# A hardware loop, one residual add and a later input load in the attention phase of a transformer kernel

## The chip, the cores and the metric

The kernel runs on one core of a Trainium2 chip. The metric is the device time of one execution in microseconds (us). A core has five engines with an instruction stream each: TensorE (PE in the profile, its weight loads as PEld), VectorE (DVE), ScalarE (ACT), GpSimd (POOL) and SyncE (SP). They order their work by semaphores. Here SP does no arithmetic; it issues DMA transfers, which 16 DMA engines carry out.

## The reference, cut to what matters

The input is 16 sequences of 512 tokens with 256 features, all float32. Four layers follow each other: attention, a mixture of experts, a chunked attention with a running state, and the mixture of experts again. The change touches the first of them only:

```python
x = x + _L0_attn_a_ref(_layernorm(x, axis=-1), w_qkv, b_qkv, w_out, b_out)
# 16 heads of 16; heads 0 to 3 look at all earlier keys, heads 4 to 15 at the last 64
scores = einsum('bhqd,bhkd->bhqk', q, k) * HEAD_DIM ** (-0.5)
w = softmax(where(mask, -inf, scores)); ctx = einsum('bhqk,bhkd->bhqd', w, v)
return ctx @ w_out + b_out
```

## The kernel before, in words

`phase_a` computes that layer for one sequence after the other, as a pipeline over iterations s = -2 to 16. In iteration s the engines do four things side by side: the end of sequence s-1 (`tail`), scores, softmax and context of sequence s (`core`), projections and row maxima of sequence s+1 (`front`), and the layer norm of sequence s+2 (`ahead`). An iteration has 20 slots, the unit of scores of one block of keys for some heads; each engine walks over the slots in an order that the code writes out, and does in each slot what the tables at lines 163 to 186 and 275 to 278 put there. There is no scheduler.

Every engine has its own `body`, called by `iterations` (line 289), which is a Python loop: all 19 iterations are written out, and each wait compares with a constant. SP has a Python loop of its own (line 407).

The data moves like this. The input of a sequence is loaded to `a_xin` (one of two buffers, 512 KB; line 302). VectorE takes `BATCH_NORM_STATS2` of it in slot 12 (line 554), then the variance, which ScalarE's `log_variance` (line 491) waits for, and normalises in slot 15 (line 587). TensorE transposes and projects in slots 0 to 4 of the next iteration. Queries and keys go to HBM twice and come back in another layout: in bfloat16 (`store_half`, `load_half`) for the row maxima, and as two float32 parts (`store_parts`, `load_parts`) for the exact scores. TensorE multiplies for the maxima into three banks of `a_FB`, VectorE reduces them to `a_mx` (line 626), TensorE transposes these, VectorE writes `a_mTg` (global heads, slot 12) and `a_mTl` (local heads, slot 19), and `m_rows` copies them to the last row of `a_qs`. Scores go to `a_S`, ScalarE exponentiates to `a_pt` (line 504), GpSimd sets the masked ones to zero (`select`, lines 420 and 427), and TensorE multiplies with V into `a_PV` two slots later (line 762).

GpSimd also adds the output bias to the input (`residual`, line 437): `a_xres` = `a_xin` + `bo` for sequence s+1, in four adds of 128x256 after the selects of slots 12, 14, 16 and 18. Its buffer is that of sequence s-1, so the first add waits for the store of that one to `x_after_a` (line 389). VectorE adds the projection of the context to it (line 653), and SP stores it.

SP's order in an iteration is that of its `body` (line 369). All its DMAs go to one hardware queue:

```python
load(s + 2, par)                          # 374
store_half(s + 1, 0), store_half(s + 1, 1), load_half(s + 1, 0), load_half(s + 1, 1)
load_parts(s, 1)
store_parts(s + 1, 0), store_parts(s + 1, 1)
# store of x_after_a of sequence s - 1      389
load_parts(s + 1, 0), m_rows(s + 1, 0), clear(s + 1), m_rows(s + 1, 1)
```

`clear` fills with zeros a part of a table that a later layer uses.

Of the kernel before, what the change touches and what calls it, by code (L numbers as in the profile page):

```python
# [29 lines left out]
def in_register(eng, value):  # L30

    return value if isinstance(value, int) else eng.to_reg(value)
# [117 lines left out]
def phase_a(nc, x_in, x_out, slots, w_qkv, b_qkv, w_out, b_out, nseq):  # L150
# [37 lines left out]
    with ExitStack() as ctx:  # L188
# [84 lines left out]


        STAT_SLOT, VAR_SLOT, LOG_SLOT, GUESS_SLOT, ROOT_SLOT, NORM_SLOT = 12, 12, 13, 14, 15, 15
        RES_SLOT = (12, 14, 16, 18)
        WEIGHTS_SLOT = 17
        HALF_AT = (1, 2)
        NREADY = 11
# [7 lines left out]
        with nc.Block() as block:  # L287

            def iterations(eng, body):

                for s in range(-2, nseq + 1):
                    body(s, s % 2, s >= 1, 0 <= s < nseq, -1 <= s < nseq - 1, s < nseq - 2)

            @block.sync
            def _(sp):
                def load(s, par):
                    rows = seq_rows(sp, x_in, s)
                    read, loaded = in_register(sp, ev(s - 2, 1, 0)), in_register(sp, 16 * s)
                    at_least(sp, ln_done, read)
                    at_least(sp, res_ready, in_register(sp, ev(s - 2, TB, TB - 1)))  # L300
                    at_least(sp, x_loaded, loaded)
                    sp.dma_start(xin[:, par], rows).then_inc(x_loaded, 16)

# [65 lines left out]
                def body(s, par, tail, core, front):  # L369
                    if tail:  # L370

                        rows = seq_rows(sp, x_out, s - 1)
                        summed, stored = in_register(sp, ev(s - 1, NTAIL, NTAIL - 1)), in_register(sp, 16 * (s - 1))
                    if 2 <= s + 2 < nseq:
                        load(s + 2, par)
                    if front:
                        store_half(s + 1, 0)
                        store_half(s + 1, 1)
                        load_half(s + 1, 0)
                        load_half(s + 1, 1)  # L380
                    if core:
                        load_parts(s, 1)
                    if front:
                        store_parts(s + 1, 0)
                        store_parts(s + 1, 1)
                    if tail:
                        at_least(sp, t_dve, summed)
                        at_least(sp, x_stored, stored)
                        sp.dma_start(rows, xres[:, 1 - par]).then_inc(x_stored, 16)
                    if front:  # L390
                        load_parts(s + 1, 0)
                        m_rows(s + 1, 0)
                        clear(s + 1)
                        m_rows(s + 1, 1)
# [18 lines left out]
            def _(pool):  # L413
# [16 lines left out]
                                                      channel_multiplier=1)  # L430
                    ins.then_inc(p_done, 1)

                def residual(s, par, b):
                    if b == 0:
                        at_least(pool, x_loaded, 16 * (s + 1))
                        at_least(pool, x_stored, 16 * (s - 1))
                    nc.gpsimd.tensor_tensor(xres[:, par, b, :], xin[:, par, b, :], bo[:], ALU.add).then_inc(res_ready, 1)

                def body(s, par, tail, core, front, ahead):
                    for u in range(NU):  # L440
                        if core:
                            select(s, u)
                        if front and u in RES_SLOT:
                            residual(s + 1, 1 - par, RES_SLOT.index(u))

                nc.gpsimd.memset(zeros[:], 0.0).then_inc(zeroed, 1)
                nc.gpsimd.memset(ident[:], 0.0).then_inc(w_ready, 1)
# [102 lines left out]
            def _(dve):  # L550
# [84 lines left out]
                def tail_use(s, par, i):  # L635
                    kind, k = TAIL[i]
                    if kind == "C":
                        at_least(dve, ch_done, ev(s, 2, k))
                        nc.vector.tensor_tensor(cl[:, k, :], TL[:], ch[:, k, :].bitcast(F32), ALU.subtract
                                                ).then_inc(t_dve, 1)  # L640
                        return
                    at_least(dve, t_done, ev(s, NTAIL, i))
                    if kind == "N":
                        v = TL[:].rearrange("p (b h c) -> p b h c", b=TB, h=4)
                        nc.vector.reciprocal(rden[:], v[:, :, :, DH]).then_inc(r_done, 1)

                        dve.wait_ge(r_done, ev(s, 4, k))
                        nc.vector.tensor_tensor(ctxn[:, :, 4 * k:4 * k + 4, :], v[:, :, :, 0:DH],
                                                rden[:].unsqueeze(3).to_broadcast([P, TB, 4, DH]),
                                                ALU.mult).then_inc(t_dve, 1)  # L650
                    else:
                        at_least(dve, res_ready, ev(s, TB, TB - 1))
                        nc.vector.tensor_tensor(xres[:, par, 2 * k:2 * k + 2, :],
                                                TL[:].rearrange("p (b h) -> p b h", b=2),
                                                xres[:, par, 2 * k:2 * k + 2, :], ALU.add).then_inc(t_dve, 1)
# [2236 lines left out]
```

## Time and profile before

| | us |
|---|---|
| median of 3 runs (lowest, highest) | 3023.85 (3022.15, 3024.25) |
| the profiled execution | 3024.25 |
| its span in the trace | 3022.5 |
| TensorE busy | 2662.5 (88%) |
| VectorE busy | 1985.1 (66%) |
| GpSimd busy | 1429.7 (47%) |
| ScalarE busy | 1377.0 (46%) |

`phase_a` takes the first 922 us of the span. The mean granted clock of TensorE in the profiled execution is 0.952 of full speed, and 0.98 in those 922 us.

How to read the rows further down: a row of the timeline has its start, its length, the engine, the line and the operation, output before input, how often it came in a row, and in square brackets the idle time of the engine before it with what ended it. A row of waits has the engine and line that waited, what it waited for, the time in all, the number of times and the longest. "SPq" is an issue of SP; "to landing" is the time from a DMA's issue to its completion. "ACTq" or "PEldq" rows are instructions that the sequencer of that engine does itself.

### The profile page before, as it was taken

Reading aid. Unit: us, or ns where it says so; the run is one execution under the profiler, and the core shown is the slowest. Engines: PE = TensorE matmul, PEld = TensorE weight load, DVE = VectorE, ACT = ScalarE, POOL = GpSimd, SP = SyncE. Lnnn points to the kernel's source line nnn. Section 1 sums busy time; section 2 is a strip of 40 time slices with the busy share of each in tenths; the row PEclk is TensorE's granted clock in tenths of the full one; section 3 lists DMA queues with packets and bytes.
Section 4 is the critical chain, followed back from the end, with each engine's and each line's share of the span. In section 5 each row is a group of like instructions: output and inputs, shape, how many; then the busy total and the mean of one; then the engine's idle time right before and its main releaser. Section 6 shows DMA issues by size and latency. Waiting matters only on the chain. (4 is left out here: it accounts for less than half of the span.)

```text
span 3022.5 us, 54573 instructions
## 1 busy us (share of the span) xinstructions
PE 2662.5 (88%) x17328; PEld 2092.1 (69%) x17344; DVE 1985.1 (66%) x4975; ACT 1377.0 (46%) x2778; POOL 1429.7 (47%) x1651
## 2 busy tenths in 40 slices
PE   4888889898886888989979999999999949999983
PEld 3556656565554677879968777778777739888872
DVE  7676766767645777665656677767768455566654
ACT  1344444444442345557754343343333327666651
POOL 2343343434340724467225424667664526555556
PEclk9999999999997989999989999999999969999997
DMA  6886877868664556679852222333332449888884
GB/s 191 187 223 158 204 184 173 220 158 205 171 155 143 205 179 219 209 263 334 280 190 84 70 76 76 120 121 123 116 115 90 168 149 317 277 307 302 303 270 147
DMA packets 274999, 565.31 MB, mean 187 GB/s; under 512 B 37152, under 2 KB 144800, under 8 KB 273696
## 3 DMA queue, kind: packets, MB, share of 16 engines
q1 hardware_dynamic: 225568, 427.55, 47.2%
q0 software_dynamic: 49152, 134.28, 13.5%
q8 instruction: 145, 2.38, 0.3%
q14 instruction: 134, 1.10, 0.1%
HBM read 275.96 MB, written 285.21 MB: 186 GB/s over the span
## 5 line engine op out<-in xcount | busy, mean ns | idle before, releaser
L504 ACT ACTIVATE a_pt<-a_S 128x384 f32<-128x384 f32 (+3 forms) x640 | 255.0, 451 | 384.2 <-PE a_S L749 384.1
L420 POOL TENSOR_SCALAR_AFFINE_SELECT a_pt<-a_pt 128x512 f32<-128x512 f32 (+1 forms) x320 | 177.8, 556 | 486.9 <-ACT a_pt L504 486.7
L1020 POOL DMA_INDIRECT slots<-f_xn,k_picks x256 | 260.6, 1018 | 247.4 <-PE f_Z L1528 96.4
L1803 POOL DMA_INDIRECT k_yg<-made,k_picks x224 | 223.2, 996 | 254.7 <-PE b_Y L2316 138.2
L2598 POOL DMA_INDIRECT f_yg<-made,k_picks x256 | 255.5, 998 | 171.0 <-PE f_Z L2791 99.7
L626 DVE TENSOR_REDUCE a_mx<-a_FB 128x2 f32<-128x384 f32 (+4 forms) x512 | 274.8, 589 | 42.7 <-PE a_FB L727 30.3
L724 PE MATMUL a_FB<-a_kb,a_qb 128*128 128x192 bf16 (+4 forms) x1008 | 199.1, 262 | 59.4 <-DVE a_mx L626 31.2
L1817 POOL DMA_INDIRECT slots<-b_staged,k_picks x160 | 163.1, 1019 | 104.6 <-issue 39.6
L762 PE MATMUL a_PV<-a_pt,a_vv 128*32 128x192 f32 (+4 forms) x2048 | 192.3, 357 | 14.2 <-POOL a_pt L427 13.7
L724 PEld LDWEIGHTS a_FB<-a_kb,a_qb 128*128 128x128 bf16 x1024 | 101.7, 100 | 124.7 <-DVE a_mx L626 58.6
L749 PE MATMUL a_S<-a_qs,a_ks 97*128 97x384 f32 (+3 forms) x640 | 176.0, 356 | 1.9 <-ACT a_pt L504 1.2
L2723 DVE SCALAR_TENSOR_TENSOR f_cb<-f_yg,k_wall,f_cb 128x256 f32<-128x256 f32 x256 | 124.1, 485 | 81.1 <-DMA f_yg<-made,k_picks 73.9
L2643 ACT COPY f_wt<-f_wexp 128x512 f32 x240 | 147.3, 620 | 58.0 <-issue 30.9
L1135 ACT COPY f_wt<-f_wexp 128x512 f32 x252 | 155.2, 620 | 39.5 <-issue 33.8
L1528 PE MATMUL f_Z<-f_xe,f_wt 128*128 128x128 f32 x1344 | 169.0, 280 | 0.0
L1528 PEld LDWEIGHTS f_Z<-f_xe,f_wt 128*128 128x128 f32 x1344 | 162.1, 197 | 0.1
L1538 PE MATMUL f_Y<-f_wt,f_ge 128*128 128x256 f32 x672 | 161.2, 383 | 0.9 <-DVE f_ye L1405 0.9
L2791 PE MATMUL f_Z<-f_xe,f_wt 128*128 128x128 f32 x1280 | 157.2, 276 | 0.0
L2801 PE MATMUL f_Y<-f_wt,f_ge 128*128 128x256 f32 x640 | 152.1, 381 | 4.4 <-DVE f_ye L2714 4.4
L2418 PE MATMUL b_PV<-b_st,b_v 128*128 128x512 f32 (+3 forms) x512 | 151.2, 439 | 0.9 <-ACT b_st L1936 0.9
L2791 PEld LDWEIGHTS f_Z<-f_xe,f_wt 128*128 128x128 f32 x1280 | 150.5, 193 | 0.2
L730 PE MATMUL a_FB<-a_mask_l,a_identb 128*128 128x192 bf16 (+1 forms) x768 | 141.2, 246 | 0.0
(395 smaller groups left out, 6876.6 us busy)
## 6 DMA issues: line engine op xcount, KB each, us to landing
f_xg<-slots SPq DMA_DIRECT2D x164, 512.0 KB, 6.1
made<-f_ye SPq DMA_DIRECT2D x164, 512.0 KB, 3.8
slots<-a_zeros SPq DMA_DIRECT2D x16, 2560.0 KB, 12.8
a_ks<-a_k_parts SPq DMA_DIRECT2D x96, 256.0 KB, 6.1
a_qs<-a_q_parts SPq DMA_DIRECT2D x192, 128.0 KB, 7.8
a_xin<-in_x SPq DMA_DIRECT2D x16, 512.0 KB, 3.9
a_k_parts<-a_kh SPq DMA_DIRECT2D x32, 256.0 KB, 10.4
a_k_parts<-a_kl SPq DMA_DIRECT2D x32, 256.0 KB, 10.6
```

What stands on the lines that cost most here:

```text
L420: ins = nc.gpsimd.affine_select(out=v[:, :, 0:P], in_=v[:, :, 0:P], compare_op=ALU.is_ge, fill=0.0, base=0, pattern=[[0, nh], [1, P]], cha ...
L504: nc.scalar.activation(pt[:, u % 4, b * w:(b + 1) * w], S[:, s_bank[2 * u + b], 0:w], ACT.Exp, scale=DH ** -0.5).then_inc(e_done, 1)
L626: nc.vector.tensor_reduce(mx[:, heads[0]:heads[0] + nh, qb], src[:, 0:nh * n].rearrange("p (h c) -> p h c", c=n), AX.X, ALU.max).then_inc( ...
L724: pe.matmul(o, qb16[:, h, qb * P:(qb + 1) * P], kb16[:, h, k0:k0 + n], start=True, stop=(h < GLOBAL))
L749: ins = pe.matmul(S[:, s_bank[i], 0:nh * n], ks[0:ONES + 1, h // 2, kb * P:(kb + 1) * P], qs[0:ONES + 1, h:h + nh, kb * P:kb * P + n], sta ...
L762: ins = pe.matmul(PV[r:r + VW, kb * P:kb * P + n], vv[:, par, kb, h, :], pt[:, u % 4, j * n:(j + 1) * n], start=(kb == 0), stop=(kb == TB ...
L1020: nc.gpsimd.indirect_dma_start(out=slots[GROUP1[s]][:, :], out_offset=bass.IndirectOffsetOnAxis(ap=picks[:, i:i + 1], axis=0), in_=xn[:, s ...
L1528: ins = pe.matmul(Z[:, b * P:(b + 1) * P], wt[:, v % WT, b, k * P:(k + 1) * P], xe[:, v % 2, k, b * P:(b + 1) * P], start=(k == 0), stop=( ...
L1803: nc.gpsimd.indirect_dma_start(out=yg[:, b, k, :], out_offset=None, in_=made[GROUP1[s]][:, :], in_offset=bass.IndirectOffsetOnAxis(ap=rout ...
L1817: nc.gpsimd.indirect_dma_start(out=slots[s // BATCH][:, :], out_offset=bass.IndirectOffsetOnAxis(ap=picks[:, j:j + 1], axis=0), in_=src[:, ...
L2598: nc.gpsimd.indirect_dma_start(out=yg[:, b, k, :], out_offset=None, in_=made[s // BATCH][:, :], in_offset=bass.IndirectOffsetOnAxis(ap=pic ...
L2791: ins = pe.matmul(Z[:, b * P:(b + 1) * P], wt[:, v % WT, b, k * P:(k + 1) * P], xe[:, v % 2, k, b * P:(b + 1) * P], start=(k == 0), stop=( ...
```

## The change

It has three parts, all in `phase_a`.

1. `iterations` becomes a hardware loop for the middle iterations. Iterations -2, -1, 0 and 13 to 16 are still written out; 1 to 12 are six passes of `Fori` over a body of two iterations, on TensorE, VectorE, ScalarE and GpSimd. SP's own Python loop stays.
2. The four adds of `residual` become one of 128x1024 after the select of slot 16. `res_ready` then counts one per sequence instead of four.
3. SP's `load(s + 2)` moves from the head of the iteration to behind `store_parts(s + 1, 1)`.

```diff
-        RES_SLOT = (12, 14, 16, 18)
+        RES_SLOT = 16
@@
             def iterations(eng, body):
-                for s in range(-2, nseq + 1):
-                    body(s, s % 2, s >= 1, 0 <= s < nseq, -1 <= s < nseq - 1, s < nseq - 2)
+                body(-2, 0, False, False, False, True)
+                body(-1, 1, False, False, True, True)
+                body(0, 0, False, True, True, True)
+                with eng.Fori(1, nseq - 3, 2) as r:
+                    body(r, 1, True, True, True, True)
+                    body(r + 1, 0, True, True, True, True)
+                body(nseq - 3, 1, True, True, True, True)
+                body(nseq - 2, 0, True, True, True, False)
+                body(nseq - 1, 1, True, True, False, False)
+                body(nseq, 0, True, False, False, False)
@@ def load
                     at_least(sp, ln_done, read)
-                    at_least(sp, res_ready, in_register(sp, ev(s - 2, TB, TB - 1)))
+                    at_least(sp, res_ready, read)
@@ SP's body
-                    if 2 <= s + 2 < nseq:
-                        load(s + 2, par)
                     if front:
                         store_half(s + 1, 0)
...
                         store_parts(s + 1, 0)
                         store_parts(s + 1, 1)
+                    if 2 <= s + 2 < nseq:
+                        load(s + 2, par)
                     if tail:
@@ GpSimd
-                def residual(s, par, b):
-                    if b == 0:
-                        at_least(pool, x_loaded, 16 * (s + 1))
-                        at_least(pool, x_stored, 16 * (s - 1))
-                    nc.gpsimd.tensor_tensor(xres[:, par, b, :], xin[:, par, b, :], bo[:], ALU.add).then_inc(res_ready, 1)
+                def residual(s, par):
+                    at_least(pool, x_loaded, 16 * (s + 1))
+                    at_least(pool, x_stored, 16 * (s - 1))
+                    nc.gpsimd.tensor_tensor(xres[:, par], xin[:, par],
+                                            bo[:].unsqueeze(1).to_broadcast([P, TB, H]),
+                                            ALU.add).then_inc(res_ready, 1)
@@ VectorE
-                        at_least(dve, res_ready, ev(s, TB, TB - 1))
+                        at_least(dve, res_ready, ev(s, 1, 0))
```

SP, before, from the end of `store_parts(s + 1, 1)` to the first half stores of the next iteration (`a_xin<-in_x` is the load, `slots<-a_zeros` is `clear`):

```order
L339 DMA a_q_parts<-a_qh 128x512
L339 DMA a_q_parts<-a_ql 128x512
L389 DMA x_after_a<-a_xres 128x4x256
L349 DMA a_ks<-a_k_parts 32x4x512 x3
L355 DMA a_qs<-a_q_parts 16x4x512 x6
L313 DMA a_qs<-a_mTg 1x4x512
L363 DMA slots<-a_zeros 640x1x1024
L313 DMA a_qs<-a_mTl 1x12x512
L302 DMA a_xin<-in_x 128x4x256
L320 DMA a_q_half<-a_q 128x512
```

SP, of the changed kernel, the same place (its line numbers are 8 higher):

```order
L347 DMA a_q_parts<-a_qh 128x512
L347 DMA a_q_parts<-a_ql 128x512
L310 DMA a_xin<-in_x 128x4x256
L397 DMA x_after_a<-a_xres 128x4x256
L357 DMA a_ks<-a_k_parts 32x4x512 x3
L363 DMA a_qs<-a_q_parts 16x4x512 x6
L321 DMA a_qs<-a_mTg 1x4x512
L371 DMA slots<-a_zeros 640x1x1024
L321 DMA a_qs<-a_mTl 1x12x512
L328 DMA a_q_half<-a_q 128x512
```

The load has moved from the last place of an iteration's row (it opened the next iteration) to right behind the stores of the parts, ahead of the store of `x_after_a`; the load that stands there is that of the sequence which VectorE's slot 12 of the same iteration reads.

GpSimd, before, from the selects of slot 15 to that of slot 19 (`a_pt<-a_pt` are the selects):

```order
L420 AFFINE_SELECT a_pt<-a_pt 128x512
L427 AFFINE_SELECT a_pt<-a_pt 128x4x64
L420 AFFINE_SELECT a_pt<-a_pt 128x4x128
L427 AFFINE_SELECT a_pt<-a_pt 128x4x128
L437 TENSOR_TENSOR a_xres<-a_xin,a_bo 128x256
L420 AFFINE_SELECT a_pt<-a_pt 128x4x128
L427 AFFINE_SELECT a_pt<-a_pt 128x4x128
L420 AFFINE_SELECT a_pt<-a_pt 128x4x128
L427 AFFINE_SELECT a_pt<-a_pt 128x4x128
L437 TENSOR_TENSOR a_xres<-a_xin,a_bo 128x256
L420 AFFINE_SELECT a_pt<-a_pt 128x512
```

GpSimd, of the changed kernel, the same place in the loop's body, as far as slot 17:

```order
L428 AFFINE_SELECT a_pt<-a_pt 128x512
L32 REGISTER_ALU
L435 AFFINE_SELECT a_pt<-a_pt 128x4x64
L32 REGISTER_ALU
L428 AFFINE_SELECT a_pt<-a_pt 128x4x128
L32 REGISTER_ALU
L435 AFFINE_SELECT a_pt<-a_pt 128x4x128
L27 ISA
L27 REGISTER_ALU
L444 TENSOR_TENSOR a_xres<-a_xin,a_bo 128x1024
L32 REGISTER_ALU
L428 AFFINE_SELECT a_pt<-a_pt 128x4x128
```

One add of four times the size stands where the third quarter stood, and register operations (`REGISTER_ALU`, and `ISA` for several in one) stand ahead of the waits.

TensorE, of the changed kernel, at the end of the loop's body and behind it (slot 19 with the last maxima, then slot 0 of iteration 13):

```order
L27 REGISTER_ALU
L733 MATMUL a_FB<-a_kb,a_qb 128x192
L739 MATMUL a_FB<-a_mask_l,a_identb 128x192
L733 MATMUL a_FB<-a_kb,a_qb 128x192
L739 MATMUL a_FB<-a_mask_l,a_identb 128x192
L27 REGISTER_ALU x2
L744 MATMUL a_FB<-a_ident,a_mx 12x128 x4
L294 REGISTER_ALU
L294 COMPARE_AND_BRANCH
L758 MATMUL a_S<-a_qs,a_ks 128x512 x2
L771 MATMUL a_PV<-a_pt,a_vv 32x192 x4
```

The matmuls are those of before in the same order; what is new between them are the register operations and, at the end of a pass, the branch back.

## Rows read from the trace of the kernel before

**Rows 1.** Stretches: start:end, length, busy time of the engines, clock, DMA share, GB/s.
```profile
0.00:922.00 922.00, 781.52 (x6512) 527.03 (x6528) 608.60 (x1268) 367.67 (x867) 346.72 (x592) 0.98 0.72 183
```

**Rows 2.** The load's line, L302: duration ns, first and last start, landing.
```profile
L302 SPq DMA_DIRECT2D a_xin<-in_x x14: 427/432/1258, 70.0 to 767.2; - x14
...
DMA to landing us min/median/max: 3.6/3.9/13.4
```

**Rows 3.** Waits in the first 922 us: in all, times, longest.
```profile
ACT a_lnv L491 <- DVE a_var L568: 68.5, 16, 18.3
...
POOL a_xres L437 <- DMA x_after_a<-a_xres: 47.0, 14, 4.0
PEld a_PV L762 <- issue: 45.0, 170, 0.4
...
PE a_FB L724 <- DVE a_mTg L633: 20.6, 15, 2.3
...
PE a_PV L762 <- POOL a_pt L427: 13.7, 20, 2.0
```

**Rows 4.** Timeline of SP's issues in one sequence.
```profile
411.99 0.37 SPq L339 DMA_DIRECT2D a_k_parts<-a_kh  x1
...
415.27 0.45 SPq L339 DMA_DIRECT2D a_q_parts<-a_ql  x1
416.11 0.37 SPq L389 DMA_DIRECT2D x_after_a<-a_xres  x1
...
446.54 0.43 SPq L302 DMA_DIRECT2D a_xin<-in_x  x1
```

**Rows 5.** Landings of the last two part stores, then of the `x_after_a` store.
```profile
DMA to landing us min/median/max: 11.8/12.3/12.8
...
DMA to landing us min/median/max: 13.3/13.3/13.3
```

**Rows 6.** Timeline of SP early on: the zero fills and the first load.
```profile
56.25 0.62 SPq L363 DMA_DIRECT2D slots<-a_zeros  x1
56.91 0.64 SPq L366 DMA_DIRECT2D slots<-a_zeros  x1
...
70.03 1.26 SPq L302 DMA_DIRECT2D a_xin<-in_x  x1
```

**Rows 7.** Timeline of VectorE around slot 12 of the same sequence.
```profile
422.19 2.21 DVE L626 TENSOR_REDUCE a_mx<-a_FB 128x1 f32<-128x512 f32 x4
424.31 1.39 DVE L554 BATCH_NORM_STATS2 a_stats<-a_xin 128x6 f32<-128x256 f32 x4
...
426.75 0.68 DVE L633 TENSOR_SCALAR a_mTg<-a_FB 4x512 fp32r<-4x512 f32 x1
```

**Rows 8.** Timeline of TensorE, slots 12 to 15.
```profile
427.49 0.26 PE L724 MATMUL a_FB<-a_kb,a_qb 128*128 128x192 bf16 x1 [1.29 <-DVE a_mTg L633]
...
431.69 0.53 PE L762 MATMUL a_PV<-a_pt,a_vv 128*32 128x192 f32 x8 [0.74 <-POOL a_pt L427]
...
436.17 0.26 PE L724 MATMUL a_FB<-a_kb,a_qb 128*128 128x192 bf16 x1 [1.42 <-DVE a_mx L626]
```

**Rows 9.** Timeline of GpSimd, the first and third add, and the select of slot 17.
```profile
429.56 0.72 POOL L437 TENSOR_TENSOR a_xres<-a_xin,a_bo 128x256 f32<-128x256 f32 x1 [3.44 <-DMA x_after_a<-a_xres]
...
436.23 0.72 POOL L437 TENSOR_TENSOR a_xres<-a_xin,a_bo 128x256 f32<-128x256 f32 x1
438.58 0.63 POOL L420 TENSOR_SCALAR_AFFINE_SELECT a_pt<-a_pt 128x512 f32<-128x512 f32 x1 [1.63 <-ACT a_pt L504]
```

**Rows 10.** Sequencers' own instructions, ns min/median/max: register operation, wait, branch.
```profile
L2643 ACTq FUSED_REGOPS  x240: 37/37/37, 2459.0 to 2913.1; - x120
...
L27 PEldq EVENT_SEMAPHORE  x1559: 51/51/1152, 24.0 to 2417.2; - x195
...
L287 SPq COMPARE_BRANCH  x1: 38/38/38, 922.4 to 922.4; - x1
```

**Rows 11.** Instruction queue (packets, MB, share); landings of the half stores (L320).
```profile
q8 instruction: 145, 2.38, 0.3%
...
DMA to landing us min/median/max: 1.7/1.8/6.6
```

More of the change, by code:

```diff
@@ L442, in body @@
                             select(s, u)
-                        if front and u in RES_SLOT:
-                            residual(s + 1, 1 - par, RES_SLOT.index(u))
+                        if front and u == RES_SLOT:
+                            residual(s + 1, 1 - par)
                 nc.gpsimd.memset(zeros[:], 0.0).then_inc(zeroed, 1)
```

## The prediction, on record before the changed kernel was run

> **What bounds the kernel now.** I read the views in this order: the busy times by stage, the waits of the first stage, SP's issues through one sequence with their landings, and then VectorE, TensorE and GpSimd in time around slot 12 of that sequence.
>
> The diff touches `phase_a` alone, which is the first 922 us of a span of 3022.5 us. TensorE is busy 781.5 us of them [rows 1]. Sequences follow each other every 53.6 us (14 loads of `a_xin` start from 70.0 to 767.2 us, so 697.2/13 [rows 2]). The chain of waits of the page lies in the last stage and says nothing on this one, so the waits of the first 922 us count: TensorE stands 20.6 us in 15 waits for VectorE's `a_mTg`, 13.7 us for GpSimd's masks; ScalarE stands 68.5 us for VectorE's variance, GpSimd 47.0 us in 14 waits for the store of `x_after_a` [rows 3]. The reader should see that VectorE's work of slots 12 and 13 (statistics, variance, `a_mTg`) releases both TensorE and ScalarE: nothing there is to spare.
>
> **The load, moved in SP's order.** Before, `load(s+2)` is issued first in iteration s: at 446.54 us in the iteration that starts near 445 us, while the DMA engines have nothing else, and half of all loads land within 3.9 us [rows 2, 4]. After, it stands behind the eight `store_parts` DMAs of 256 KB. SP issues those from 411.99 to 415.27 us in the sequence shown, and the store of `x_after_a` at 416.11 [rows 4]; the load goes between the two, at about 415.7 us.
>
> When does it land there? The last two stores of parts need 11.8 and 12.8 us, so the last lands at 415.27 + 12.8 = 428.1. The `x_after_a` store, also 512 KB, needs 13.3 us and lands at 416.11 + 13.3 = 429.4, i.e. 1.3 us after it [rows 5]. Transfers of this queue thus land in the order of issue. A load does so too: the one issued at 70.03 us behind the zero fills of 56.25 and 56.91 us is the slowest of all, 13.4 us against 3.9 [rows 2, 6]. So I put the load where the store now lands: 429.4 us. The store lands 1 to 2 us later.
>
> Who needs it? `BATCH_NORM_STATS2` of sequence s+2, slot 12 of VectorE, started at 424.31 us [rows 7]. It has a wait for `x_loaded` in front of it, which is now met some 27 us ahead (446.5 + 3.9 against 424.3 + 53.6). After the change VectorE stands there for 429.4 - 424.3 = 5.1 us. Queued behind it on VectorE are the variance, `a_mTg` (426.75) and the reduces of slots 12 to 19. TensorE waits for `a_mTg` already, 1.29 us to 427.49 [rows 7, 8], so it has no slack to give: its next matmuls start 5.1 us later. ScalarE, in order too, holds its exponentials behind `log_variance`, which waits for the same variance.
>
> Is this sequence a usual one? GpSimd's wait for the store is 3.44 us here and 47.0/14 = 3.36 on average [rows 3, 9], so landings lie 0.1 us earlier on average: 5.0 us a sequence. The load is issued in 14 iterations (s = 0 to 13): 14 x 5.0 = 70 us. Bounds: if VectorE could catch up in slots 12 to 19, it could at best use the idle time in which it and TensorE now wait there, 0.74 + 1.42 = 2.2 us [rows 8], leaving 14 x 2.8 = 39 us. If the read from HBM moved at half the store's rate, it would land 1.3 us later, 88 us. If transfers did not land in order, the load would be there after 3.9 us and cost 0. I take 70.
>
> **The residual, four adds made one.** Four adds of 128x256 at slots 12, 14, 16, 18 (0.72 us each [rows 9]) become one of 128x1024 at slot 16: 4 x 0.72 = 2.9 us, the same work; a cheaper start is worth 0.1 us at most. What goes is the 3.44 us for which GpSimd stands before the first add: at slot 16 (436.23) the store has landed even when it lands 2 us later. TensorE gave 0.74 us for that wait, at 431.69; but behind it, at 436.17, it waits 1.42 us for VectorE's reduces, which do not depend on GpSimd, and would wait 2.16 instead [rows 8]. So what is late next is VectorE, and I count 0. Bounds: -0.9 us a sequence (13.7/15 [rows 3]) if all of it paid, and +0.7 if the 2.9 us in one piece delayed `select(17)`: it starts at 438.58 after 1.63 us of idle time, and 436.23 + 2.9 = 439.1 is 0.5 us later, with two slots to its use. 0 is nearer to both.
>
> **The Python loop made a hardware loop.** On TensorE, VectorE, ScalarE and GpSimd, iterations 1 to 12 now run as six passes of a body of two. SP is still written out. Waits in the body compare with registers, so register operations come in: in TensorE's body 218 `REGISTER_ALU` and 24 `ISA` for two sequences, 121 each; the engine's 88 separate waits per sequence become 66. VectorE has 133 register operations per pass, ScalarE 153, GpSimd 69. No row shows one on TensorE. On ScalarE a fused pair takes 37 ns, and a wait of TensorE's sequencer 51 [rows 10]. With 51 ns all exposed: (121 - 22) x 51 = 5.0 us a sequence, 61 us in twelve. With all of it under matmuls in flight: 0. TensorE executes 88 waits a sequence today, 4.5 us, and yet no wait of its matmuls is laid to issue: those behind which it stands name other engines [rows 3]. That puts it near the lower end; I take 0.5 us a sequence, 6 us. The other three have far fewer operations than time.
>
> At the end of a pass `COMPARE_AND_BRANCH` goes back, five times. A branch itself takes 38 ns [rows 10]. TensorE's body is about 1,750 instructions with its weight loads, so its head is no longer at hand. Instructions arrive in blocks: 145 took 0.3% of 16 engines' 3022.5 us, 1.0 us each, and the smallest transfers land in 1.7 us [rows 11]. I take 2.5 us per return, 12.5 us in all, since the last instruction of the body (`mT`, four transposes) leaves TensorE's queue nearly empty. Bounds: 0.2 us in all (the branch alone) and 5 x 12.8 = 64 us, if a block waited like a store of parts.
> The Trainium skill says in "Runtime: NRT & Kernel Launch", section Instruction fetch mechanics, that prefetch is sequential and a taken branch out of the current window stalls for a DMA fetch. No run here shows a taken backward branch. By that rule the 12.5 us stand; by the 38 ns row alone the sum would be 12 us lower, and the sign the same.
>
> **The sum**, against the profiled execution (3024.25 us, 1.75 above its span and 0.4 above the median of the runs shown): 3024.25 + 70 + 0 + 6 + 12.5 = 3112.75. I predict 3112 us. The later phases are the same instructions.
>
> **The rivals.**
> 1. VectorE catches up part of the stall. For it: TensorE is ahead by up to three banks of PSUM when VectorE stops. Against: the wait for `a_mTg` is one of those already there, and all that follows it starts from the same state, only later. 3024 + 39 + 18 = 3081 us, or 3063 if the loop costs nothing too.
> 2. The loop is dear: each return costs what a queued transfer does, and register operations stand in the open. For it: `issue` is named before TensorE's weight loads for `a_PV` 170 times, 45.0 us [rows 3]. Against: matmuls cover them today. 3024 + 70 + 64 + 18 = 3176 us.
> 3. The load does not queue behind the stores and lands in time (by 419.6 us); only the loop is left. Against: rows 5 and 6. 3024 + 18 = 3042 us, or 3031 with GpSimd's wait paid.
> 4. Faster than before: GpSimd's wait for the store is what decides, its removal pays 0.9 us in each of 14 sequences, the load lands ahead of 424.3 and branches are free. The price is 12 us: 3012 us. It decides only if the load lands within 8.6 us of its issue, where everything behind that position now takes 12 to 13.
>
> **How the numbers follow.** Forecast 63%, with its own range from 3085 to 3145 (stall 4.4 to 6.3 us, loop 5 to 35 us); rival 1 12%, rival 2 12%, rival 3 8%, rival 4 5%. From 3060 to 3155 lie the forecast, rival 1 and a part of rival 2: eight in ten. A change under 0.2% (6 us) can't be told from none; faster than that is rival 4 (5%), within it the cheapest end of rival 3 (3%), the rest is slower, 92%.
>
> **What would show it.** `BATCH_NORM_STATS2` gets an idle time of about 5 us with the DMA `a_xin<-in_x` named, 14 times, some 70 us in all; the load's median landing goes from 3.9 to 13 us or more. The wait of GpSimd's residual for `x_after_a` is gone. Sequences come every 58 to 60 us, and the later phases keep their lengths. A stretch of 2 to 3 us without matmuls before slot 0 of every second sequence shows the return. The prediction is wrong if VectorE has no wait at slot 12, if TensorE's added idle time there is under 3 us a sequence, or if the register operations open gaps in every slot.

## The result, and the profile of the changed kernel

The changed kernel takes 3108.05 us (median of 4 runs, 3103.61 to 3119.7), the kernel before 3024.05 us beside it: a ratio of 1.0282 with a 95% interval of [1.0252, 1.0311], 84 us slower. The prediction said 3112 us. Its total holds. Its term for the residual (0) and the one for the loop's returns (12.5) do not, as the experiments show, and the errors cancel.

The profiled execution took 3117.4 us with a span of 3115.7. Its first phase as one stretch, beside [rows 1] (start:end, length, busy time of TensorE, its weight loads, VectorE, ScalarE and GpSimd, granted clock, DMA share, GB/s):

```profile
0.00:1012.80 1012.80, 810.69 (x6528) 548.01 (x6528) 589.51 (x1268) 368.71 (x867) 341.46 (x544) 0.92 0.65 166
```

The first phase ends with the last store of `x_after_a`. SP issues of that store, of the kernel before and of the changed one (duration ns, first and last start):

```profile
L389 SPq DMA_DIRECT2D x_after_a<-a_xres x16: 370/384/467, 149.3 to 919.5; - x16
```
```profile
L397 SPq DMA_DIRECT2D x_after_a<-a_xres x16: 376/3606/5662, 155.5 to 1012.8; - x16
```

So the phase grew from 919.5 to 1012.8 us, by 93.3. What follows took 3022.5 - 919.5 = 2103.0 us before and 3115.7 - 1012.8 = 2102.9 after: nothing. (The profiled execution is 9 us above the median of the runs, so the phase's 93.3 us stand beside 84 of the time.) The waits of the first phase of the changed kernel (in all, times, longest), to be laid beside [rows 3]:

```profile
ACT a_lnv L500 <- DVE a_var L577: 146.6, 16, 19.9
...
PE a_FB L733 <- DVE a_mTg L642: 96.8, 15, 7.8
DVE a_stats L563 <- DMA a_xin<-in_x: 79.9, 14, 9.8
...
PE a_S L758 <- DMA a_qs<-a_mTl: 17.6, 5, 3.7
PE a_FB L733 <- DVE a_mx L635: 17.1, 45, 1.7
...
PE a_FB L701 <- DVE a_xl L613: 11.9, 14, 2.3
```
```profile
PE a_PV L771 <- POOL a_pt L435: 2.6, 6, 0.6
```

In the kernel before, the waits for `a_mx` and `a_xl` were:

```profile
PE a_FB L724 <- DVE a_mx L626: 31.2, 44, 2.1
...
PE a_FB L692 <- DVE a_xl L604: 15.4, 16, 2.3
```

TensorE's account of the phase, each entry after minus before:

| entry | before | after | difference |
|---|---|---|---|
| wait for `a_mTg` | 20.6 | 96.8 | +76.2 |
| wait in front of slot 0 (`a_S`), five times | 0 | 17.6 | +17.6 |
| wait for `a_mx` in front of `a_kb,a_qb` | 31.2 | 17.1 | -14.1 |
| wait of `a_PV` for the masks | 13.7 | 2.6 | -11.1 |
| wait for `a_xl` | 15.4 | 11.9 | -3.5 |
| busy | 781.5 | 810.7 | +29.2 |
| sum | | | +94.3 |

The sum is 1 us from the 93.3 us of the phase. The reader should see that the largest new wait is not the whole account: TensorE got 29 us of its old waits back and was busy 29 us longer with the same matmuls.

The stall in time. SP's queue (its last row takes 3.46 us, where the median was 0.38 before: SP itself stood there), then VectorE, then TensorE, all of the changed kernel in one sequence:

```profile
581.49 0.44 SPq L347 DMA_DIRECT2D a_q_parts<-a_ql  x1
582.04 0.55 SPq L310 DMA_DIRECT2D a_xin<-in_x  x1
582.69 3.46 SPq L397 DMA_DIRECT2D x_after_a<-a_xres  x1
```
```profile
595.31 1.41 DVE L563 BATCH_NORM_STATS2 a_stats<-a_xin 128x6 f32<-128x256 f32 x4 [5.10 <-DMA a_xin<-in_x]
...
597.66 0.68 DVE L642 TENSOR_SCALAR a_mTg<-a_FB 4x512 fp32r<-4x512 f32 x1
```
```profile
598.40 0.34 PE L733 MATMUL a_FB<-a_kb,a_qb 128*128 128x192 bf16 x1 [6.39 <-DVE a_mTg L642]
```

```profile
L310 SPq DMA_DIRECT2D a_xin<-in_x x14: 383/396/552, 93.3 to 886.8; - x14
...
DMA to landing us min/median/max: 11.5/13.1/15.5
```

The last fence is the load's line over the phase, beside [rows 2]. The load is issued at 582.04, right behind the last store of parts, and `BATCH_NORM_STATS2` starts at 595.31, 13.3 us later; TensorE gets its matmuls 3.1 us after that. The wait of [rows 8], 1.29 us, has become 6.39.

### The profile page after: what moved, and what is told of

Its sections match the earlier page's. It is cut to its first block and busy times, and to the rows that moved or that the text cites. A ratio compares the mean times of both kernels' runs of the same rounds, so it can differ in the third digit from the quotient of the medians.

```text
span 3115.7 us, 57509 instructions
## 1 busy us (share of the span) xinstructions
PE 2696.4 (87%) x17344; PEld 2115.6 (68%) x17344; DVE 1967.0 (63%) x4975; ACT 1379.1 (44%) x2778; POOL 1425.7 (46%) x1603
## 3 DMA queue, kind: packets, MB, share of 16 engines
q0 software_dynamic: 49152, 134.28, 13.1%
## 5 line engine op out<-in xcount | busy, mean ns | idle before, releaser
L733 PE MATMUL a_FB<-a_kb,a_qb 128*128 128x192 bf16 (+4 forms) x1024 | 215.2, 275 | 121.0 <-DVE a_mTg L642 96.8
L758 PE MATMUL a_S<-a_qs,a_ks 97*128 97x384 f32 (+3 forms) x640 | 186.3, 374 | 20.7 <-DMA a_qs<-a_mTl 17.6
L2652 ACT COPY f_wt<-f_wexp 128x512 f32 x240 | 147.1, 620 | 56.2 <-issue 29.1
L739 PE MATMUL a_FB<-a_mask_l,a_identb 128*128 128x192 bf16 (+1 forms) x768 | 153.3, 262 | 0.0
```

The lines of the kernel that those rows point to most:

```text
L733: pe.matmul(o, qb16[:, h, qb * P:(qb + 1) * P], kb16[:, h, k0:k0 + n], start=True, stop=(h < GLOBAL))
L758: ins = pe.matmul(S[:, s_bank[i], 0:nh * n], ks[0:ONES + 1, h // 2, kb * P:(kb + 1) * P], qs[0:ONES + 1, h:h + nh, kb * P:kb * P + n], sta ...
```

## The experiments

All were run beside the kernel before, whose medians were 3024.87, 3025.86 and 3024.4 us in the three groups. In the diffs "..." stands for lines left out.

### The load alone

```diff
-                    if 2 <= s + 2 < nseq:
-                        load(s + 2, par)
                     if front:
                         store_half(s + 1, 0)
...
                         store_parts(s + 1, 1)
+                    if 2 <= s + 2 < nseq:
+                        load(s + 2, par)
```

> The kernel before with one edit: SP's load(s + 2) behind store_parts(s + 1, 1); everything written out, four residual adds. Theory (stall plus clock): VectorE stands 5.0 to 5.7 us before BATCH_NORM_STATS2 in each of 14 sequences, 70 to 80 us in all; TensorE's added idle time is about 20 us less, since its waits of 0.74 us for GpSimd and 1.42 us for VectorE behind that place go, and about 25 us of lower clock come on top (matmul pitch of L724/L730 doubled for some 6 us after each stall). Sum +70 to +78 us, 3094 to 3102 us. Rival (the loop is the larger part of the 84 us): +30 to +45 us, 3054 to 3069 us.

Measured: 3099.24 us, ratio 1.0259 [1.0212, 1.0306], 74 us slower. Its first phase as a stretch, and the waits in it:

```profile
0.00:1001.40 1001.40, 803.91 (x6528) 547.28 (x6528) 601.16 (x1268) 367.91 (x867) 348.09 (x592) 0.93 0.66 168
```
```profile
PE a_FB L724 <- DVE a_mTg L633: 98.3, 15, 7.8
...
DVE a_stats L554 <- DMA a_xin<-in_x: 75.9, 14, 9.7
...
PE a_FB L724 <- DVE a_mx L626: 24.0, 42, 1.9
...
PE a_PV L762 <- POOL a_pt L427: 4.2, 7, 1.6
```

VectorE stalls 75.9 us and the time grows by 74. The load is the greater part of the change. The theory's account holds too: beside the late `a_mTg`, TensorE's waits for `a_mx` and the masks fell by 16.7 us (7.2 and 9.5), and its busy time rose by 22.4, from 781.5 to 803.9, at a lower granted clock. But the wait of `a_PV` for the masks fell from 13.7 to 4.2 us though no add of GpSimd was touched: behind a stall of VectorE, GpSimd catches up.

### The residual alone

```diff
-        RES_SLOT = (12, 14, 16, 18)
+        RES_SLOT = 16
...
+                    nc.gpsimd.tensor_tensor(xres[:, par], xin[:, par],
+                                            bo[:].unsqueeze(1).to_broadcast([P, TB, H]),
+                                            ALU.add).then_inc(res_ready, 1)
```

> The kernel before with one edit: one residual add of 128x1024 at slot 16 instead of four. Theory: GpSimd's 47.0 us of waiting for the store go, and with them TensorE's 13.7 us of waiting for masks; its wait for VectorE's reduces grows by as much (1.42 to 2.16 us a sequence), so 0, 3018 to 3027 us. Rival: the wait is worth its own 0.9 us a sequence, 3024 - 12 = 3012 us. Second rival: 2.9 us of GpSimd in one piece delay select(17) and TensorE: +5 to +10 us.

Measured: 2996.95 us, ratio 0.9916 [0.9886, 0.9945]: 28 us faster, where my sum had 0. The stretch of its first phase:

```profile
0.00:900.10 900.10, 776.20 (x6528) 521.42 (x6528) 594.23 (x1268) 367.24 (x867) 340.74 (x544) 0.99 0.74 187
```
```profile
PE a_FB L725 <- DVE a_mx L627: 27.6, 46, 1.3
...
PE a_PV L763 <- POOL a_pt L427: 2.6, 6, 0.6
```

The phase is 919.5 - 900.1 = 19.4 us shorter, of which TensorE's wait for the masks gives 11.1, that for `a_mx` 3.6 and its busy time 781.5 - 776.2 = 5.3. VectorE is busy 594.2 us instead of 608.6 [rows 1], with the same 1268 instructions. The other 8 us of the span lie in the later phases, whose instructions are the same; the table further down comes back to them.

### The loop alone

```diff
-                for s in range(-2, nseq + 1):
-                    body(s, s % 2, s >= 1, 0 <= s < nseq, -1 <= s < nseq - 1, s < nseq - 2)
+                flat(-2, 1)
+                with eng.Fori(1, nseq - 3, 2) as r:
+                    for j in range(2):
+                        body(r + j if j else r, (1 + j) % 2, True, True, True, True)
+                flat(nseq - 3, nseq + 1)
```

> The kernel before with one edit: iterations 1 to 12 as six passes of a hardware loop on TensorE, VectorE, ScalarE and GpSimd. Theory: five returns of 3.2 to 3.7 us at the start of iterations 3, 5, 7, 9 and 11, 17 us, and register operations at 0 to 0.3 us a sequence: +17 to +22 us with what the clock adds after each return, 3041 to 3046 us. Rival (register operations in the open): +40 us or more, spread over all slots. Rival (the 3.5 us at those starts are a late copy of a_mTl, a consequence of the later load, not of the loop): +0 to +4 us, no idle time at those starts.

Measured: 3046.93 us, ratio 1.0073 [1.0053, 1.0093], 22 us slower; the phase ends at 948.6 us, 29.1 later. TensorE in time at a return, and its waits:

```profile
460.61 1.22 PE L756 MATMUL a_S<-a_qs,a_ks 97*128 97x512 f32 x2 [3.55 <-DMA a_qs<-a_mTl]
```
```profile
PE a_FB L731 <- DVE a_mx L633: 34.8, 41, 2.7
...
PE a_S L756 <- DMA a_qs<-a_mTl: 16.7, 5, 3.6
```

TensorE stands 3.3 us at each of five returns. The DMA named is not their cause: in the kernel before, `a_S` of slot 0 starts with no wait at 444.67, ahead of SP's issue of that DMA at 445.65:

```profile
444.67 0.71 PE L749 MATMUL a_S<-a_qs,a_ks 97*128 97x512 f32 x2
```
```profile
445.65 0.77 SPq L313 DMA_DIRECT2D a_qs<-a_mTl  x1
```

What does stand in these waits is a transfer of code. The DMA view of the stretch 457.1 to 460.6 us, the wait above, has one packet of 16 KB on the queue that carries instructions:

```profile
q8 instruction: 1, 0.02, 2.4%
```

It starts at 457.54 us, 0.5 us after TensorE's last matmul has ended, and takes 1.3 us. The same holds at all seventeen returns of the traces (five each here, in the changed kernel and in the kernel with only TensorE in the loop, two with four sequences in a pass): one such packet starts 0.4 to 1.0 us into the wait and takes 0.9 to 1.5 us. What fills the rest of the 3.2 to 3.7 us isn't shown.

The sequences between two returns have as much idle time on TensorE as before, 5.7 to 6.0 us by adding the idle times of its matmuls, so its register operations open no gap.

### The load between the two stores of parts

```diff
                         store_parts(s + 1, 0)
+                    if 2 <= s + 2 < nseq:
+                        load(s + 2, par)
+                    if front:
                         store_parts(s + 1, 1)
```

> The kernel before with one edit: SP's load(s + 2) between store_parts(s + 1, 0) and store_parts(s + 1, 1), so 1 MB less stands before it in the queue. Theory (transfers of the queue land in order of issue): it lands about 2.6 us earlier than in e1_load, VectorE stands 2.0 to 2.8 us before BATCH_NORM_STATS2, 14 times, 28 to 39 us; of that 1.5 to 2.2 us a sequence are absorbed, and the clock does not fall: +5 to +20 us, 3029 to 3044 us. Rival (landing does not depend on the place in the queue behind the first stores): as e1_load, within 5 us of it.

Measured: 3054.41 us, ratio 1.0108 [1.0062, 1.0155], 30 us slower. `BATCH_NORM_STATS2` waits 35.5 us in 14, as the queue order has it; but the loss is 30 and not the 5 to 20 I gave:

```profile
PE a_FB L725 <- DVE a_mTg L634: 50.3, 15, 4.3
```

TensorE's wait grew by 29.7 us, by nearly as much as VectorE stalls. A short stall is hardly absorbed either: 30 us of 35.5.

### Matmuls that fill the wait

```diff
+                    if kind == "m" and FRONT[j][0] == "mT" and 1 <= s < nseq - 1:
+                        pe.wait_ge(t_dve, ev(s - 1, NTAIL, 0))
+                        for _ in range(WARM):
+                            pe.matmul(TL[:], wh[:, 0, 0:P], wh[:, 0, 0:SEQ], start=True, stop=True)
                     at_least(pe, f_dve, ev(sj, NF, j))
```

The changed kernel's granted clock around the stall of the sequence above is 0.62 of full speed, between the levels of 1.2 and 2.4 GHz, after 6.4 us of idle time, then 1.00 again:

```profile
577.00:587.00 10.00, 10.00 (x92) 6.44 (x91) 7.06 (x12) 4.64 (x13) 4.32 (x8) 1.00 1.05 175
587.00:598.40 11.40, 4.65 (x55) 3.14 (x52) 5.79 (x20) 1.60 (x5) 2.47 (x5) 0.92 1.07 350
598.40:604.80 6.40, 6.40 (x51) 4.80 (x52) 4.31 (x11) 2.46 (x7) 2.82 (x5) 0.62 1.04 325
604.80:609.00 4.20, 3.67 (x43) 2.36 (x41) 4.04 (x11) 1.18 (x3) 3.03 (x5) 1.00 0.65 263
```

> The load is moved as in e1_load (3099 us), and in iterations 1 to 14 TensorE runs 22 extra 128x512 matmuls of the weights into the accumulator TL, whose results are overwritten unused, just ahead of its wait for the reciprocal root a_mTg. The reciprocal root still comes some 6 us late. Theory (clock): after a wait of over 6 us TensorE's granted clock falls to 0.62 and its next rows run at half pitch, which is the part of the loss that my sum lacked, 25 to 29 us of the phase. With the extra matmuls the granted clock stays at 1.00 behind the wait, the wait in front of the a_FB rows shrinks to 1 to 2 us, and the time is 3070 to 3082 us. Rival (the clock is beside the point: the loss is the wait itself and VectorE being late): 3094 to 3104 us, with the same periods of 58 to 60 us. Rival (the extra matmuls overhang the wait or take power from the rest): above 3105 us.

Measured: 3102.64 us, ratio 1.0242 [1.0221, 1.0263]; the load alone has 1.0259. The first rival's number. The phase and its waits:

```profile
0.00:998.10 998.10, 859.82 (x6820) 588.86 (x6836) 610.20 (x1268) 368.43 (x867) 348.81 (x592) 0.97 0.65 169
```
```profile
PE a_FB L729 <- DVE a_mx L627: 37.5, 38, 2.7
...
PE a_FB L729 <- DVE a_mTg L634: 22.4, 15, 3.9
```
```profile
L705 PE MATMUL a_TL<-a_wh 128*128 128x512 f32 x308 | 74.1, 395 | 0.0
```

The mean clock rises from the 0.93 of the load alone to 0.97, and TensorE's own work falls from its 803.9 us to 859.8 - 74.1 = 785.7, near the 781.5 of before. But the wait for `a_mx` rises from the 24.0 us of the load alone to 37.5. One short spell of lower clock is left (0.56 from 597 to 600 us, after a wait of 2.05 us). So of 18 us that TensorE's own work got shorter, 14 came back as waiting for VectorE, which is late there anyhow, and the end moved by 3 us. The lower clock is seen; a loss of its own beside the late VectorE does not show, within the few us that the intervals leave.

### Only TensorE in the loop

The edit is that of the loop alone, with the straight code kept for every engine but TensorE.

> Only TensorE's instruction stream goes into the loop over two sequences; the other four engines keep their straight code. Theory: the 22 us of e3_loop are TensorE's, five loop returns of 3.4 us in front of slot 0 (17 us) and register operations ahead of its waits (5 us), so this kernel takes 3042 to 3049 us, with five waits of 3.2 to 3.7 us in front of a_S. Rival (another engine's return is what TensorE waits for, or the registers of the others): 3024 to 3034 us, and the five waits of over 3 us are gone or under 1 us.

Measured: 3050.13 us, ratio 1.0076 [1.006, 1.0092], 1 us above the range of my theory and far from the rival.

```profile
PE a_S L758 <- DMA a_qs<-a_mTl: 17.5, 5, 3.7
```

The loop's cost is TensorE's alone.

### Four sequences in a pass

```diff
-                with eng.Fori(1, nseq - 3, 2) as r:
-                    for j in range(2):
+                with eng.Fori(1, nseq - 3, 4) as r:
+                    for j in range(4):
```

> All engines loop, but the body holds four sequences instead of two, so the loop returns twice and not five times; twelve sequences still take their counts from registers. Theory (the loss of e3_loop is 3.4 us for each return and some 0.4 us for each looped sequence): 3 returns fewer, 3047 - 10 = 3034 to 3040 us, with two waits of 3.2 to 3.7 us in front of a_S. Rival (the registers cost it all, and the wait at a return only takes over idle time): 3045 to 3050 us. Rival (a longer body makes each return dearer in proportion to its length): two waits of 6 us or more and 3040 to 3050 us.

Measured: 3034.18 us, ratio 1.0018 [1.0004, 1.0032]. Three returns fewer are 12.8 us, 4.2 each; the two that are left are preceded by waits of 3.5 and 3.7 us, no longer than with the half body. At 4.2 each, five returns are 21 of the loop's 22 us, which leaves 1 us for the register operations of twelve sequences. By the lengths of the first phase (948.6 us with five returns, 934.4 with two) a return costs 4.7 us, and of the loop's 29.1 us some 5 are left. The intervals of the two times are 4 and 6 us wide to either side, so what the register operations cost, between nothing and a few us, is open.

### Four adds at slot 16

```diff
-        RES_SLOT = (12, 14, 16, 18)
+        RES_SLOT = 16
...
+                        if front and u == RES_SLOT:
+                            for b in range(TB):
+                                residual(s + 1, 1 - par, b)
```

> The kernel before with one edit: GpSimd's four quarter adds of the residual stand together behind slot 16, where they stood one behind each of slots 12, 14, 16 and 18. e2_res (one add of the whole at slot 16) took 2997 us, 28 us less than before, where my sum had nothing for it. Theory (place): what it won is that no add stands ahead of the masks of slots 13 to 16, for which TensorE's a_PV waits; so TensorE's idle time before a_PV on a_pt falls from 37.7 us to 15 to 18 us, and the time is 2995 to 3003 us. Rival (merging: one instruction for four, less start-up and fewer semaphores): a_PV still waits 30 us or more and the time is 3015 to 3025 us. Rival (four together hold the masks of slot 17 up longer than one does): 3003 to 3015 us.

Measured: 2998.98 us, ratio 0.9915 [0.9899, 0.993]. The same gain as with one add: the place pays, the merging does not. (One add of 128x1024 takes 2.36 us and not the 4 x 0.72 = 2.9 of the prediction; that it is cheaper changes nothing here.)

### One add at slot 12, one at slot 14

The edit is that of the residual alone with `RES_SLOT = 12` and `RES_SLOT = 14`.

> The kernel before with the residual as one add of 128x1024 (2.36 us) at slot 12 instead of four quarters at 12, 14, 16 and 18. Theory (place): the add waits there for the store of the sequence before, as the first quarter did (3.4 us), and now holds the masks of slot 13 up by 1.6 us more, so TensorE's idle time before a_PV on a_pt stays at 35 us or grows, and the time is 3020 to 3040 us. Rival (one instruction in place of four is what paid in e2_res, whatever its place): 2995 to 3008 us.

> As e10_one12 with the one add at slot 14. Theory (place): in e2_res's trace GpSimd reaches slot 14's end some 4 us after slot 12's, about when the store of the sequence before has landed, so the wait is short (under 1 us) and the add itself holds the masks of slot 15 up by 2.4 us, of which TensorE sees a part: 2998 to 3012 us. Rival (slot 14 is as early as slot 12): 3018 us or more. Rival (any slot behind the store's landing is the same): 2994 to 3000 us, and the best version is between slots 14 and 16.

Measured: slot 12 takes 3035.1 us, ratio 1.0033 [1.0016, 1.005], 11 us slower than before, as the theory had it: TensorE's waits of `a_PV` for the masks are 36.0 us instead of 13.7. Slot 14 takes 3057.47 us, 1.01 [1.0078, 1.0122], and no theory of mine had that: only the open range of the first rival (3018 us or more) holds it, and that rival's reason is late masks. Here the masks are fine and yet it is the slowest of the three.

```profile
PE a_FB L725 <- DVE a_mx L627: 58.8, 32, 4.0
...
PE a_PV L763 <- POOL a_pt L427: 2.8, 7, 0.6
```

TensorE waits 58.8 us for VectorE's `a_mx`, 27.6 more than before. GpSimd and VectorE in time there:

```profile
452.17 2.36 POOL L436 TENSOR_TENSOR a_xres<-a_xin,a_bo 128x1024 f32<-128x1024 f32 x1
```
```profile
451.67 0.55 DVE L577 TENSOR_TENSOR a_yy<-a_yy,a_var 128x4 f32<-128x4 f32 x1
452.25 2.30 DVE L579 TENSOR_SCALAR a_yy<-a_yy 128x4 f32<-128x4 f32 x1
454.59 0.54 DVE L581 TENSOR_TENSOR a_rstd<-a_guess,a_yy 128x4 f32<-128x4 f32 x1
455.17 2.35 DVE L588 TENSOR_SCALAR a_xn<-a_xin,a_mean,a_rstd 128x256 f32<-128x256 f32 x4
```

An operation on four elements a partition takes 2.30 us, and ends at 454.55, as GpSimd's add does at 454.53. With the add at slot 16 the same operation takes 0.56 us, and the four of `a_xn` 1.71 us; in the kernel before, with quarter adds at slots 12 and 14, these four take 2.61:

```profile
426.66 0.56 DVE L579 TENSOR_SCALAR a_yy<-a_yy 128x4 f32<-128x4 f32 x1
427.26 0.16 DVE L581 TENSOR_TENSOR a_rstd<-a_guess,a_yy 128x4 f32<-128x4 f32 x1
427.46 1.71 DVE L588 TENSOR_SCALAR a_xn<-a_xin,a_mean,a_rstd 128x256 f32<-128x256 f32 x4
```
```profile
433.03 2.61 DVE L587 TENSOR_SCALAR a_xn<-a_xin,a_mean,a_rstd 128x256 f32<-128x256 f32 x4
```

The add is not the only culprit. The 0.56 us above end at 427.22, and a mask of GpSimd (a select of 0.63 us) that began just ahead ends at 427.19; in the kernel before, where it started between two masks (432.26 us), the operation took 0.17 us. With the one add at slot 12, `a_xn` takes 2.63 us although the add has ended 1.4 us before it starts:

```profile
440.49 2.35 POOL L436 TENSOR_TENSOR a_xres<-a_xin,a_bo 128x1024 f32<-128x1024 f32 x1 [2.93 <-DMA x_after_a<-a_xres]
```
```profile
444.25 2.63 DVE L588 TENSOR_SCALAR a_xn<-a_xin,a_mean,a_rstd 128x256 f32<-128x256 f32 x4
```

There the masks of slots 13 to 15, late behind the wait for the store and the add, run from 442.80 to 446.18 with pauses of 0.13 us at most, into the normalisation. So GpSimd reaches VectorE in two ways: an add beside VectorE's operations holds them up itself, and an add ahead of the masks makes these late and sets them beside the normalisation. Summed over the first phase of the kernel before, VectorE's layer-norm operations behind the statistics (lines 560 to 587) run some 47 us longer than each would at its line's shortest; 32 of these fall to operations with only masks beside them and 14 to those that an add met. With the residual's edit 33 us are left, 30 and 2; with one add at slot 12 it is 41 and 10, at slot 14 31 and 36. From the operation that first reads `a_guess` to the end of `a_xn` VectorE takes 4.25 us before, 3.31 with the add at slot 16, 4.42 at slot 12 and 5.76 at slot 14 (medians). `BATCH_NORM_STATS2` itself takes at most 0.43 us in all of these traces: it is not held up.

The Trainium skill, "SBUF — State Buffer", section "SBUF: two separate sides", says that VectorE in a mode with two ports, or with two inputs in SBUF while GpSimd reads SBUF, and GpSimd share one pair of ports under an exclusive lock for a whole instruction, and that the one that starts first gets it. By that rule the two ends coincide, and the trace agrees: the add started first, 452.17 against 452.25, and the ends are 454.53 and 454.55.

### Load and residual; load and loop

The edits are those above, two at a time.

> Two of the three edits, the later load and the one add of the residual at slot 16, without the loop. Alone they gave +74 us (e1_load) and -28 us (e2_res). Theory (one slack, used twice): in e1_load the wait of 5.4 us per sequence already lets GpSimd catch up (TensorE's idle time before a_PV on a_pt fell from 37.7 us to 17.4 us with no edit of the residual), so the add's new place has nothing left to give beside the later load: 3092 to 3100 us, BN_STATS2 waits some 78 us. Rival (the two add up): 3025 + 74 - 28 = 3071 us, 3066 to 3078. Rival (half of it is left, because fewer waits behind the stall also count): 3080 to 3090 us.

> The later load and the loop over two sequences, with the residual left as four quarter adds at slots 12 to 18. Theory (the loop's 4.3 us per return stands in front of slot 0, the load's stall in slot 12, so they add up): 3025 + 74 + 22 = 3121 us, 3115 to 3128, and the changed kernel's 3108 us then means that the residual still gives back some 13 us beside the two. Rival (the time lost at a return gives the load nothing to catch up with, but the idle time is shared, so the two overlap): 3104 to 3114 us, and the residual is worth nothing beside them.

Measured: load and residual 3080.82 us, ratio 1.0168 [1.0136, 1.02]; load and loop 3135.19 us, ratio 1.0351 [1.0319, 1.0383]. My theory missed both: the first is 11 us below its range, at the near end of the second rival's 3080 to 3090, and the second 7 us above the theory and above the rival too. The residual is worth 18 us beside the load and 27 beside load and loop, so most of what it gives alone is left; two waits of the load and residual show where it comes from, beside 98.3 us and 24.0 us of the load alone:

```profile
PE a_FB L725 <- DVE a_mTg L634: 90.6, 15, 8.1
...
PE a_FB L725 <- DVE a_mx L627: 18.4, 45, 2.0
```

With the load alone, the first quarter add meets VectorE's variance between the landing and `a_mTg`; from the start of the statistics to `a_mTg` VectorE takes 2.76 us (median), and 2.22 with the residual's edit beside it.

The lengths of the first phase (start of the last store of `x_after_a` in each profile) put all the pieces together, without the later phases, which took from 2093 to 2103 us in these profiles with the same instructions:

| kernel | phase, us | against before |
|---|---|---|
| before | 919.5 | |
| residual | 900.1 | -19.4 |
| loop | 948.6 | +29.1 |
| load | 1001.4 | +81.9 |
| load, residual | 984.1 | +64.6 (sum of the two: 62.5) |
| load, loop | 1038.3 | +118.8 (sum of the two: 111.0) |
| all three | 1012.8 | +93.3 (sum of the three: 91.6) |

In the phase the three edits add up to within 2 us, and load and loop to within 8. The times do not add up as well: 74 + 22 - 28 = 68 against 84. The table says where the 16 us come from. Every edited kernel's time against the kernel before is less than its phase's length against that of before, by 7 to 9 us in this table (74 for 81.9, 22 for 29.1, -28 for -19.4, 84 for 93.3). An offset of some 8 us that belongs to the kernel before is thus counted three times in the sum of the times and once in the whole. Its later phases took 2103.0 us in its profile, against 2092.7, 2094.8 and 2096.4 with one edit; why, one profile cannot show.

## Why the prediction held, and where it did not

**The load's landing: right.** I put it at 429.4 us, 13.7 us after its issue at 415.7, and its median landing is 13.1. The stall of 5.0 us a sequence: 79.9 us in 14, of which the first alone is 9.8, so (79.9 - 9.8)/13 = 5.4 for the others, and (75.9 - 9.7)/13 = 5.1 with the load alone. The term of 70 us was too small by 10, half of it that one first stall, which my single sequence could not show. Sequences come every (886.8 - 93.3)/13 = 61.0 us, where I had 58 to 60.

**Full pass-through: right in its size, wrong as an account.** TensorE's wait for `a_mTg` grew by 76.2 us for 79.9 us of stall, and rival 1 (VectorE catches up) is out as a path of its own: the kernel with half the stall shows it too. But I let everything else stand still. It did not: 29 us of other waits went away, as rival 1 supposed, and 29 us of busy time came at a lower granted clock, 0.92 for 0.98. Neither was in my sum, and they cancel.

**The residual: wrong.** The step that failed is "behind it, at 436.17, it waits 1.42 us for VectorE's reduces, which do not depend on GpSimd, and would wait 2.16 instead". No semaphore ties them, but VectorE is slowed by GpSimd's adds and by the masks that these make late: `a_xn` took 2.61 us and takes 1.71, and VectorE from `a_guess` to its end 4.25 and 3.31. TensorE's idle time from one slot 0 to the next fell from 5.95 to 5.03 us (medians), so both the 0.74 us and a part of the 1.42 went. Alone the edit gives 28 us of the time, 19.4 of the phase. The phase's -19.4/16 = -1.2 us a sequence lies outside my bounds, next to the lower one of -0.9; I had taken 0 as nearer to both ends. Rival 4 had a gain from this edit, of 0.9 us a sequence through the masks alone, but needed the load to land in time, and it did not.

**The register operations: 6 us expected, 1 found by the times and 5 by the phases.** They open no gap, as I had it; the size stays open.

**The return: 12.5 us expected, 21 found.** The term was too small: the wait is 17.6/5 = 3.5 us instead of 2.5, and each return costs 4.2 in the time. The 38 ns of the branch's row [rows 10] do not hold for it, and a packet of code moves in each of these waits. The Trainium skill says in "Runtime: NRT & Kernel Launch", section Instruction fetch mechanics, that a taken branch out of the current window stalls for a DMA fetch. The trace agrees, with one packet of 16 KB in each wait of 3.2 to 3.7 us.

**Rival 2's sum.** Its 3176 us add 18 us, which hold the cheap price of the returns, to the dear one of 64. Dear returns with the 6 us for registers make 3024 + 70 + 64 + 6 = 3164, and with the registers in the open too, at 61 us, 3219. The changed kernel's 3108 us lie below all three.

In the sum: 70 + 0 + 6 + 12.5 = 88.5 us expected; single edits measured 74 - 28 + 22 (1 of it registers), and all together 84. The 28 us that I missed on the residual stand against 4 on the load, 4 on the loop and the 16 us by which the whole exceeds its parts, most of them the offset above. That the total came within 4 us of the measured time is luck: without the experiments this would have passed for a prediction right in its parts.

**The best version.** The residual's edit alone, with the load at the head of the iteration and no loop, takes 2996.95 us: 28 us faster than the kernel before and 111 faster than the changed one.

## What to carry to other kernels

Before a load is moved behind stores on one queue, take the landing time of what stands there now and lay it beside the start of the first instruction that needs the load; here that gave the stall as 70 us where 76 to 80 were measured. Where GpSimd and VectorE share no semaphore they can still hold each other up: move a GpSimd operation, and what it makes late, away from the slots in which VectorE's chain is critical, and judge its place by VectorE's durations, not only by its own waits. And close the account per engine, busy time included; a total that fits may be two errors.

## What the runs showed of the hardware

- A VectorE operation on 128x4 elements took 2.30 us beside a GpSimd add of 2.36 us, 0.56 us beside a GpSimd mask, and ended with each; between two masks it took 0.17 us.
- TensorE's granted clock fell to 0.62 after 6.4 us of idle time, and, in the kernel with filled waits, to 0.56 after 2.05 us of it, though TensorE had been busy 7.70 of the 10 us that held that wait.
- SP stood 3.46 us at the issue of the `x_after_a` store behind the eight part stores and the load, 5.66 us at the longest, where that issue took 0.38 us in the middle before. So one more transfer of 512 KB in the row cost SP some 3 us.
- A loop return of TensorE costs 3.2 to 3.7 us of waiting whether the body holds two sequences or four, and one 16 KB packet of instructions moves within it. That packet takes 0.9 to 1.5 us; why the wait is longer than that is open.
